# Sharing out PSUM's eight banks anew in a decoder layer: two banks for maxima, two for exponentials, three for preparation

### What is the reference?

```python
x = x + self_attention(layernorm(x))          # 16 heads of 16, causal, interleaved rope
x = x + cross_attention(layernorm(x), ctx)    # 16 heads of 16, 512 context rows of 192
t = layernorm(x) * gamma + beta
top1 = argmax(t @ gate.T); weight = softmax(t @ gate.T)[top1]
slot = rank of the token within its expert (capacity 512)
x = x + weight * (gelu(dispatch(t) @ wi[e]) @ wo[e])[top1, slot]
```

### What was edited?

One bank goes from the maxima's score tiles to the ring. The ring's two semaphore pairs become three, and each count that was taken modulo two is taken modulo three. The experts' output keeps banks 6 and 7 under a name of its own.

```diff
-N_S, N_E = 3, 2
+N_S, N_E, N_R = 2, 2, 3
...
-        pv_bank = ps[:, 5, :]
-        r_bank = [ps[:, n, :] for n in (6, 7)]
+        pv_bank = ps[:, N_S + N_E, :]
+        r_bank = [ps[:, N_S + N_E + 1 + n, :] for n in range(N_R)]
+        y_bank = [ps[:, n, :] for n in (6, 7)]
...
-        ring_full = two("ring_full")
-        ring_moved = two("ring_moved")
+        ring_full = [sem(f"ring_full{n}") for n in range(N_R)]
+        ring_moved = [sem(f"ring_moved{n}") for n in range(N_R)]
...
         def bank(name):
-            return r_bank[cnt.ring[name] % 2]
+            return r_bank[cnt.ring[name] % N_R]
...
             def take(name, *reads):
-                for n in (0, 1):
-                    counts = [cnt.ring[r] // 2 + 1 for r in reads if cnt.ring[r] % 2 == n]
-                    counts += [cnt.ring[name] // 2] * (cnt.ring[name] % 2 == n)
+                for n in range(N_R):
+                    counts = [cnt.ring[r] // N_R + 1 for r in reads if cnt.ring[r] % N_R == n]
+                    counts += [cnt.ring[name] // N_R] * (cnt.ring[name] % N_R == n)
                     wait(pe, ring_moved[n], max(counts, default=0))
                 return bank(name)
```

More of the change, by code:

```diff
@@ L365, in full @@
             n = cnt.ring[name]
-            eng.wait_ge(ring_full[n % 2], n // 2 + 1)
+            eng.wait_ge(ring_full[n % N_R], n // N_R + 1)
         def bank(name):
-            return r_bank[cnt.ring[name] % 2]
+            return r_bank[cnt.ring[name] % N_R]
         def filled(ins, name):
-            ins.then_inc(ring_full[cnt.ring[name] % 2], 1)
+            ins.then_inc(ring_full[cnt.ring[name] % N_R], 1)
         def moved(eng, *names):
-            for n in (0, 1):
-                wait(eng, ring_moved[n], max([cnt.ring[name] // 2 + 1 for name in names if cnt.ring[name] % 2 == n], default=0))
+            for n in range(N_R):
+                wait(eng, ring_moved[n], max([cnt.ring[name] // N_R + 1 for name in names if cnt.ring[name] % N_R == n], default=0))
         def ring_uses(n):
-            return (len(cnt.ring) + 1 - n) // 2
+            return (len(cnt.ring) + N_R - 1 - n) // N_R
         def moves(ins, name):
-            ins.then_inc(ring_moved[cnt.ring[name] % 2], 1)
+            ins.then_inc(ring_moved[cnt.ring[name] % N_R], 1)
         def stack_full(a, b):
@@ L936, in down @@
                             for k, (lhs, rhs) in enumerate(((h_hi, w_hi), (h_hi, w_lo), (h_lo, w_hi))):
-                                mm = pe.matmul(r_bank[half][:, i * D:(i + 1) * D], lhs[:, n, q], wo_of(rhs, par)[:, n, :],
+                                mm = pe.matmul(y_bank[half][:, i * D:(i + 1) * D], lhs[:, n, q], wo_of(rhs, par)[:, n, :],
                                                start=(n == 0 and i == 0 and k == 0), stop=(n == IC - 1 and k == 2), skip_group_check=True)
@@ L1234, in _ @@
                         dve.tensor_copy(yb[:, par, 2 * half:2 * half + 2, :],
-                                        r_bank[half].rearrange("p (t d) -> p t d", t=2)).then_inc(y_free, 1)
+                                        y_bank[half].rearrange("p (t d) -> p t d", t=2)).then_inc(y_free, 1)
             dve.wait_ge(d_rg, 16 * B)
```

### What did one profiled run look like?

How to read it: one execution, slowest core, us unless ns; L and a number is a source line. 1 busy time by engine, 2 the same in 40 slices (tenths; PEclk the granted TensorE clock), 3 DMA queues, 4 the chain that set the end, 5 groups by cost and what they waited for, 6 DMA issues and landing times. The chain is left out here.

```text
span 855.4 us, 12616 instructions
## 1 busy us (share of the span) xinstructions
PE 700.7 (82%) x4360; PEld 392.6 (46%) x4361; DVE 551.6 (64%) x1338; ACT 416.8 (49%) x848; POOL 140.3 (16%) x145
## 2 busy tenths in 40 slices
PE   5578889989989999987999897889786369999950
PEld 2334445545533433553343233423223268998940
DVE  4387667675688776578867868777732536576543
ACT  1206436545543666433655564466363056586530
POOL 2432022011112201133010111300212400000015
PEclk9779999989979999988999898999797569999985
DMA  9564912921920560456066016740000155285276
GB/s 234 146 122 90 169 41 81 177 66 54 148 41 2 107 117 1 80 111 101 1 113 130 2 37 112 154 168 0 26 26 0 44 204 180 116 285 189 116 243 223
DMA packets 63854, 90.99 MB, mean 106 GB/s; under 512 B 7156, under 2 KB 54772, under 8 KB 61236
## 3 DMA queue, kind: packets, MB, share of 16 engines
q1 hardware_dynamic: 60216, 85.82, 41.4%
q0 software_dynamic: 1536, 4.20, 1.5%
q10 hardware_dynamic: 2048, 0.27, 0.2%
HBM read 62.74 MB, written 27.26 MB: 105 GB/s over the span
## 5 line engine op out<-in xcount | busy, mean ns | idle before, releaser
L1053 DVE TENSOR_REDUCE mx<-ps 128x1 f32<-128x512 f32 (+3 forms) x512 | 282.8, 585 | 135.5 <-PE ps L763 70.2
L624 ACT ACTIVATE prob<-ps 128x512 f32<-128x512 f32 (+3 forms) x512 | 250.4, 519 | 230.6 <-PE ps L782 125.3
L780 PE MATMUL ps<-qst,kst 98*128 98x512 bf16 (+3 forms) x512 | 180.8, 357 | 29.9 <-ACT prob L624 20.8
L760 PE MATMUL ps<-kst,qst 96*128 96x512 bf16 (+3 forms) x512 | 176.6, 360 | 32.0 <-DVE mx L1053 24.2
L780 PEld LDWEIGHTS ps<-qst,kst 98*128 98x128 bf16 x512 | 50.4, 99 | 178.9 <-ACT prob L624 117.1
L796 PE MATMUL ps<-prob,v 128*32 128x512 f32 (+3 forms) x1024 | 122.4, 552 | 4.7 <-ACT pv_sb L691 3.5
L760 PEld LDWEIGHTS ps<-kst,qst 96*128 96x128 bf16 x512 | 52.3, 102 | 69.4 <-DVE mx L1053 39.8
L583 POOL TENSOR_TENSOR parts<-rem,parts 128x512 bf16<-128x512 f32 x32 | 36.9, 1156 | 207.7 <-ACT parts L644 207.7
L782 PE MATMUL ps<-cstb 128*128 128x128 bf16 x256 | 58.3, 228 | 0.0
L763 PE MATMUL ps<-cstb 128*128 128x128 bf16 x256 | 58.1, 229 | 0.0
L746 PE MATMUL ps<-wqkv_sb,xnT 128*128 128x512 f32 (+1 forms) x128 | 50.1, 534 | 2.9 <-issue 1.4
(11 more groups left out here) (124 smaller groups left out, 1019.5 us busy)
## 6 DMA issues: line engine op xcount, KB each, us to landing
spill<-parts SPq DMA_DIRECT2D x32, 384.0 KB, 2.9
w_raw<-in_wi SPq DMA_DIRECT2D x10, 1024.0 KB, 6.2
w_raw<-in_wo_e SPq DMA_DIRECT2D x10, 1024.0 KB, 8.5
qst<-spill SPq DMA_DIRECT2D x15, 384.0 KB, 5.4
qst<-spill SPq DMA_DIRECT2D x45, 128.0 KB, 6.3
kst<-spill SPq DMA_DIRECT2D x15, 384.0 KB, 7.8
kst<-spill SPq DMA_DIRECT2D x45, 128.0 KB, 8.4
dsp<-disp SPq DMA_DIRECT2D x11, 512.0 KB, 7.5
```

The costliest lines, as they stand in the source:

```text
L624: act.activation(prob[:, kt, h, q0:S], e_bank[n % N_E][:, q0:S], ACT.Exp, scale=SCALE).then_inc(e_done, 1)
L760: mm = pe.matmul(dst[:, o:o + w], qst[p][0:SROWS, h, qt * P:(qt + 1) * P], kst[p][0:SROWS, h, 0:w], start=True, stop=True)
L780: mm = pe.matmul(dst[:, q0:S], kst[p][0:XROWS, h, kt * P:(kt + 1) * P], qst[p][0:XROWS, h, q0:S], start=True, stop=True)
L1053: i = dve.tensor_reduce(mx[:, JOBS.index(j) % 2, hh, qt:qt + 1], s_bank[k % N_S][:, o:o + w], AX_X, ALU.max)
```

### What were the times without the change?

| | |
|---|---|
| time, median of 3 runs (lowest, highest) | 855.67 us (854.36, 856.91) |
| the profiled execution: its time, its span | 857.4 us, 855.4 us |
| TensorE matmul busy (weight load) | 700.7 us (392.6 us) |
| VectorE, ScalarE, GpSimd busy | 551.6, 416.8, 140.3 us |
| 60 to 560 us of the span (most of the attention): matmul, VectorE, ScalarE busy | 447.9, 358.4, 261.2 us |
| maxima, 512 instructions: busy, idle before them | 282.8, 135.5 us |
| exponentials, 512 instructions: busy, idle before them | 250.4, 230.6 us |
| from 660 us on (the experts and the end) | 195 us |

### What did the forecast say?

The prediction took TensorE's strictly in-order stream, stopped by whichever reader returns banks late, as the bound up to the experts. From 855.7 us, +4.5 + 18.6 - 6.7 = +16, about 14 taken, gave 870 us, range 854 to 888.

### What happened to the run time?

The kernel now needs 1.2% more time.

The kernel became slower: 864.5 us (863.41 to 867.41, 4 runs) against 855.01 us (852.45 to 856.91, 4 runs), a ratio of 1.012 with a 95% interval of 1.008 to 1.016. The profiled execution of after spans 865.4 us, that of before 855.4 us.

What follows compares the result with a forecast made beforehand.

Steps and rivals of the forecast that it cites:

- the experts would not move: The experts after the attention: they keep their banks, so the 195 us from 660 us on should stay the same.
- The loss: TensorE's score tiles for maxima, with two banks instead of three: longer waits for VectorE, +4.5 and +18.6 us.
- 60 waits for maxima: TensorE between 60 and 560 us with three banks: it already waited 60 times for a maximum, 46.0 us.
- a reduction of 0.62 us: VectorE's maxima: with two banks TensorE waits for a reduction one later, lengthening each wait by up to 0.62 us.
- where VectorE is held by preparation: Waits for maxima during VectorE's preparation share: up to 37 us longer, half taken, 18.6 us, because exponential banks often hold TensorE simultaneously.
- the plain hand-over: Cross-attention without preparation: 0.07 us lost per four score slots, about 4.5 us over 64 such groups.
- The gain: Preparation's ring: a third bank removes TensorE's waits for a ring bank, the largest 2.9, 2.4 and 1.4 us, 6.7 us together.
- The 2 us taken off at the end: Whole sum: +16 us cut to about 14, since some hides behind TensorE's waits for exponentials.
- The way to the other side: Exponentials hold TensorE wherever maxima would, so the lost bank costs nothing and ring waits go: 849 us; faster given 0.17.

### Why was the prediction right?

**The cause.** The kernel lost 9.5 us as the net of two things that were measured apart. Taking the third bank from the maxima alone costs 2.7% (876.9 us, ratio 1.027, 1.0228 to 1.0312), because TensorE takes its work strictly in order: with both banks unread it stops, 87 times instead of 39 between 60 and 560 us, and everything behind it, the exponentials' tiles above all, is late. The same bank as a third one for preparation (in the ring) gives 1.5% back. The forecast, 870 us in a range of 854 to 888, had this mechanism and the sign; it named a loss at the maxima and a smaller gain in preparation. It also said that the experts would not move, and they did not: what follows the last copy of the attention values took 209.2 us before and 206.3 after.

**What the forecast did not name** is TensorE's clock. Behind some of the added stops its granted clock stood at the lower of its two levels, 1.2 GHz; from the first copy of the values to the last this came to 64.9 us before and 78.5 after. As an estimate at half the speed this makes at most 6.8 of the 13.6 us by which that stretch became longer. It does not replace the cause above: executions at the same clock over the whole span (0.910) took 863.41 us after, and 853.17 and 854.54 before.

**The loss, forecast at 4.5 + 18.6 = 23.1 us,** measured 23 us (17 to 20 between executions at the same clock). That the sum came out this closely is luck, since its steps were wrong against each other. It counted 60 waits for maxima by adding those ahead of weight loads (39) and those ahead of matmuls (21); the trace shows the same standstill in both, each of the 21 overlapping one of the 39, so there were 39. It let each of them grow by a reduction of 0.62 us and took half. Those that fall into a layer norm's statistics did grow by about that half, from 1.13 us (18 waits, 20.3 us) to 1.45 (23 waits, 33.3 us), but 48 of the 87 are new, and most of those are short: waits of 0.3 us on average, in which VectorE did nothing but reductions, went from 12 to 41.

**Where the loss lies.** The forecast put 18.6 of 23.1 us where VectorE is held by preparation, and 4.5 at the plain hand-over. Of the 32.8 us by which the waits for maxima rose between 60 and 560 us (28.4 to 61.2), 13.0 stand where VectorE worked on the norms' statistics and inverse roots, 8.5 in other preparation, 0.9 in the steps that each job has once, and 10.4 where it did reductions alone; so preparation has about two thirds of the added waits, less than forecast. With the statistics of eleven of the twelve layer norms left out, the lost bank still cost 1.75%, 15 us, and TensorE waited for maxima 89 times with two banks against 19 with three. So this part of the norms has about a third of the loss; by the two intervals it could be a tenth or six tenths. How the rest divides between other preparation and the bare hand-over was not run by itself.

**The gain, forecast at 6.7 us,** measured 1.5%, 13 us (uncertain by 0.6%, 5 us), 8 to 11 us between executions at the same clock, and 6.2 us at the last copy of the values in the two executions that were traced. It was probably put too low, and with the loss nearly right that is most of the distance from 870 to 864.5 us; by how much it was too low stays open. Its 6.7 us added the weight-load and the matmul row of the same two waits, and left out the smaller rows; the weight loads' waits for a preparation bank came to 2.9 + 1.4 + 1.3 + 1.3 + 0.4 = 7.3 us between 60 and 560 us, so the rows alone would have given nearly the same number. That a shorter stop of an engine that works in order also brings its later work forward would make the return larger than these waits, but no run shows it by itself. That the return is not special to preparation was shown by giving the bank to the exponentials instead: 864.3 us (1.0133, 1.0087 to 1.0179), a return of 1.4%, though there the waits for exponentials fell by 28.5 us and those for maxima rose by 11.7.

**The 2 us taken off at the end,** for what hides behind the waits for exponentials, went the right way: those waits fell by 23.7 us while those for maxima rose by 32.8. Their size in time was not measured.

**The way to the other side** held that TensorE would be stopped by the exponentials wherever the maxima stop it, so that the lost bank costs nothing. With the bank alone taken away the kernel lost 23 us, so this is refuted.

### What carries over to other kernels?

Where one in-order engine feeds several readers from a fixed set of banks, the total of a wait's row does not rank the owners of a bank: a third bank for the exponentials, which took 28.5 us from their waits and added 11.7 to those for maxima, and a third bank for preparation, which took away 6.6 us of its waits and 3.8 of the others, gave back the same 12 to 13 us, and the bank taken from the maxima, whose waits were a third of the largest row (28.4 against 90.5 us), cost nearly twice that. Try each owner alone before trading. Look at the granted clock behind a stop before putting all of a delay down to the stop. When waits are counted, take one row for each standstill: a weight load and its matmul show it twice.

### What was not expected?

A reader that falls behind need not lose time itself. VectorE ran through its norm at the same pace with two banks as with three, and lost its time afterwards, 1.63, 0.84, 1.16 and 0.96 us at a time, waiting for tiles that TensorE had not made while it was stopped. TensorE was late twice over: behind two standstills of 1.92 and 1.07 us its granted clock was 0.52 for four microseconds, and eight matmuls that took 1.07 us in the kernel before took 1.93.

Leaving out the statistics of eleven norms, small operations of 0.15 to 0.4 us on VectorE, saved 40 us of 855, 4.6%, although VectorE was busy for only 64% of the span. In the two traced executions, whose spans differ by 44.9 us, the last copy of the values came at 646.2 us before and at 609.6 with them left out, so 36.6 us were saved up to there. The clock probably has a large share: between the first copy and the last it was 0.94 before and 0.98 without the statistics, 64.9 against 20.5 us at the lower level, which as an estimate at half the speed is up to 22 us. What the shorter work alone is worth was not separated from it.

The Trainium skill, Perfetto Trace Analysis, section Matmuls, says that independent groups of matmuls should rotate through different PSUM banks, so that one is read out while the next is made. The score tiles do so in both kernels, and the length of the rotation counts: with two banks for the maxima in place of three, and nothing else changed, the kernel took 2.7% longer.
